# A quantised feed-forward as last stage: turning the second half's silus in other banks, with maxima by pairs of tiles and another order of the closing norms

## The edit

The second half's silus get banks 0, 1, 4 and 5 instead of 4 to 7. `turn_silu` does two tiles at a time: the second half's first pair (banks 0 and 1) is turned as soon as each silu is there, the second pair (banks 4 and 5) once VectorE has rounded the first half's tiles out of them. Both stand ahead of `turn_hidden(0)` in TensorE's order. The integers are turned into banks 2 and 3, the second products go to banks 6 and 7. The maxima are taken in two reductions of two tiles, each behind its own semaphore count. On VectorE the statistics of both halves come ahead of both closing parts of the norm; ScalarE's order is as it was.

```diff
-        xt_bank, h_bank, row_bank, turn_bank, y_bank = bank[0:2], bank[2:4], bank[4:8], bank[0:2], bank[2:4]
+        xt_bank, h_bank, turn_bank, y_bank = bank[0:2], bank[2:4], bank[2:4], bank[6:8]
+        row_bank = [bank[4:8], bank[0:2] + bank[4:6]]
+        row_pair = [[g.psum[:, 4:6, :], g.psum[:, 6:8, :]], [g.psum[:, 0:2, :], g.psum[:, 4:6, :]]]
...
-            def turn_silu(m):
+            def turn_silu(m, pair):
                 hf, c = m // CHUNKS, m % CHUNKS
                 pe.wait_ge(silu_ready, m + 1)
-                if hf and c == 0:
+                if hf and pair:
                     pe.wait_ge(big_dve, 1)
-                    pe.wait_ge(big_act, 2)
-                for t in range(N):
-                    ins = nc.tensor.transpose(row_bank[t][:, c * P:(c + 1) * P], act_cols[:, hf, c, t * P:(t + 1) * P], g.ident[:])
+                for t in (2 * pair, 2 * pair + 1):
+                    ins = nc.tensor.transpose(row_bank[hf][t][:, c * P:(c + 1) * P], act_cols[:, hf, c, t * P:(t + 1) * P], g.ident[:])
                 if c == CHUNKS - 1:
                     ins.then_inc(g_psum, 1)
...
                     if hf:
                         pe.wait_ge(hqt_ready, pair + 1)
+                    elif not pair:
+                        pe.wait_ge(conv_ready, ITEMS)
...
                     pe.wait_ge(hqt_ready, 2 * hf + t // 2 + 1)
-                    if hf == 0 and t == 0:
-                        pe.wait_ge(conv_ready, ITEMS)
+                    if t == 0:
+                        pe.wait_ge(big_act, 2)
...
             for m in range(2, ITEMS):
                 first_product(m)
+                turn_silu(m - 2, 0)
                 if m - 2 < CHUNKS:
-                    turn_silu(m - 2)
+                    turn_silu(m - 2, 1)
+            for m in (ITEMS - 2, ITEMS - 1):
+                turn_silu(m, 0)
+            for m in range(CHUNKS, ITEMS):
+                turn_silu(m, 1)
             pe.wait_ge(const_done, 3)
             turn_hidden(0)
-            for m in range(CHUNKS, ITEMS):
-                turn_silu(m)
             second_product(0)
             turn_hidden(1)
             second_product(1)
...
             def round_rows(hf):
-                dve.wait_ge(g_psum, hf + 1)
-                steps.step(nc.vector.tensor_reduce(top2[:, cols(hf)], g.psum[:, 4:8, :], AX.X, ALU.max,
-                                                   apply_absolute_value=True))
+                for pair in range(2):
+                    dve.wait_ge(g_psum, 2 * hf + pair + 1)
+                    at = N * hf + 2 * pair
+                    steps.add(nc.vector.tensor_reduce(top2[:, at:at + 2], row_pair[hf][pair], AX.X, ALU.max,
+                                                      apply_absolute_value=True))
+                steps.settle()
...
-            round_rows(0)
-            round_rows(1)
+            for hf in range(2):
+                round_rows(hf)
             for hf in range(2):
                 rows(hf)
+            for hf in range(2):
                 finish(hf)
```

More of the change, by code:

```diff
@@ L2847, in round_rows @@
                     n = N * hf + t
-                    nc.scalar.activation(big[:, n, :], row_bank[t], ACT.Identity, scale=scale2[:, n:n + 1], bias=magic[:, 0:1])\
+                    nc.scalar.activation(big[:, n, :], row_bank[hf][t], ACT.Identity, scale=scale2[:, n:n + 1], bias=magic[:, 0:1])\
                         .then_inc(big_act, 1)
@@ L2922, in round_rows @@
                     n = N * hf + t
-                    ins = nc.vector.tensor_scalar(big[:, n, :], row_bank[t], scale2[:, n:n + 1], MAGIC, ALU.mult, ALU.add)
+                    ins = nc.vector.tensor_scalar(big[:, n, :], row_bank[hf][t], scale2[:, n:n + 1], MAGIC, ALU.mult, ALU.add)
                 ins.then_inc(big_dve, 1)
```

## The program it belongs to

```python
def act_quant(x):
    scale = 127.0 / jnp.clip(jnp.max(jnp.abs(x), axis=-1, keepdims=True), 1e-05)
    return jnp.clip(jnp.round(x * scale), -128, 127) / scale

def weight_quant(w):
    scale = 1.0 / jnp.clip(jnp.mean(jnp.abs(w)), 1e-05)
    return jnp.clip(jnp.round(w * scale), -1, 1) / scale

def bit_linear(x, w):                      # the forward value of it
    return jnp.einsum('bsd,hd->bsh', act_quant(x), weight_quant(w))

h = bit_linear(x, w1)                      # 128 -> 512
h = depthwise_conv1d(h.transpose(0, 2, 1), conv_w, conv_b)   # 3 taps over the sequence
h = jax.nn.silu(h.transpose(0, 2, 1))
x = _layernorm(x + bit_linear(h, w2))      # 512 -> 128
```

## Baseline

| | |
|---|---|
| median of 3 runs | 811.54 us (808.39 to 813.8) |
| the profiled execution | 808.25 us, span 806.5 us |
| busy in the span | PE 645.0 (80%), DVE 571.9 (71%), ACT 475.8 (59%) |
| first maxima of the last stage start | 757.12 us |
| last turn of silus ends | 788.57 us |
| last operation on ScalarE starts | 802.53 us |

### Its profile

The page is one execution under the profiler, slowest core; times in us unless marked ns, Lnnn a source line. Parts: engine busy times, 40 slices in busy tenths (PEclk is TensorE's granted clock), DMA queues, the critical chain, the costliest instruction groups (busy, mean ns, idle before and its releaser), DMA issues. The chain is left out here.

```text
span 806.5 us, 19865 instructions
## 1 busy us (share of the span) xinstructions
PE 645.0 (80%) x8112; PEld 468.4 (58%) x8112; DVE 571.9 (71%) x1238; ACT 475.8 (59%) x746; POOL 361.4 (45%) x344
## 2 busy tenths in 40 slices
PE   6996789999999786873689698979888944999343
PEld 2332467777777665543367588847787943455122
DVE  4897678777786465467579869369977647788586
ACT  4573578777786532882479663469845323566474
POOL 6597377667665440443569700038830001555000
PEclk9899699999999977986789999989989986799667
DMA  7464500000000000000000000000000004200000
GB/s 246 159 209 144 163 2 3 3 2 3 2 4 2 2 1 1 1 2 0 1 2 2 2 1 3 2 1 2 2 2 2 2 0 124 87 2 2 0 1 26
DMA packets 19770, 24.50 MB, mean 30 GB/s; under 512 B 4488, under 2 KB 15952, under 8 KB 19680
## 3 DMA queue, kind: packets, MB, share of 16 engines
q1 hardware_dynamic: 19248, 23.23, 9.1%
q10 hardware_dynamic: 432, 0.01, 0.0%
HBM read 20.54 MB, written 2.69 MB: 29 GB/s over the span
## 5 line engine op out<-in xcount | busy, mean ns | idle before, releaser
L678 POOL TENSOR_TENSOR probs_lo<-probs,probs_hi 128x768 f16<-128x768 f32 x64 | 105.1, 1644 | 59.8 <-ACT probs L872 54.6
L929 DVE TENSOR_REDUCE max_cols<-banks 128x2 f16<-128x768 f32 x64 | 61.5, 961 | 19.6 <-PE banks L759 19.4
L871 ACT ACTIVATE probs_hi<-banks 128x768 f16<-128x768 f32 x64 | 51.8, 810 | 25.5 <-PE banks L781 25.1
L872 ACT ACTIVATE probs<-banks 128x768 f32<-128x768 f32 x64 | 51.5, 805 | 0.0
L1711 POOL TENSOR_TENSOR g_diag_products<-g_probs,identity_two 128x512 f32<-128x512 f32 x32 | 40.7, 1272 | 21.4 <-ACT g_probs L2025 13.4
L2566 ACT ACTIVATE n_probs<-banks 128x1024 f32<-128x1024 f32 x32 | 32.7, 1023 | 29.4 <-PE banks L2492 29.3
L2427 POOL TENSOR_TENSOR n_max_diag<-n_identity_h,n_max_cols 128x512 f16<-128x512 f16 x32 | 33.3, 1040 | 36.5 <-DVE n_max_cols L2628 33.8
L1704 POOL TENSOR_TENSOR g_values_lo<-g_values,g_values_hi 128x512 f16<-128x512 f32 x16 | 18.0, 1126 | 66.7 <-DVE g_values L2139 66.7
L800 PE MATMUL banks<-values_hi,probs_hi 128*128 128x65 f16 x384 | 42.2, 195 | 6.7 <-DVE out_normal L946 3.8
L2628 DVE TENSOR_REDUCE n_max_cols<-banks 128x2 f32<-128x512 f32 x64 | 41.0, 683 | 8.4 <-PE banks L2468 8.3
L1820 PE MATMUL banks<-g_values_hi,g_probs_cols_hi 128*128 128x65 f16 (+1 forms) x384 | 41.6, 198 | 2.8 <-DVE g_probs_cols_lo L2150 2.2
(11 more groups left out here) (531 smaller groups left out, 2302.2 us busy)
## 6 DMA issues: line engine op xcount, KB each, us to landing
c_wide<-ssm_c_rows SPq DMA_DIRECT2D x8, 512.0 KB, 4.5
abs_z<-ssm_c_rows SPq DMA_DIRECT2D x4, 512.0 KB, 4.3
soft_tail<-ssm_c_rows SPq DMA_DIRECT2D x4, 512.0 KB, 4.2
w_all<-in_L_ffn_w_dram SPq DMA_DIRECT2D x2, 512.0 KB
narrow_parts<-nk_parts SPq DMA_DIRECT2D x6, 128.0 KB, 3.0
narrow_parts<-nq_parts SPq DMA_DIRECT2D x6, 128.0 KB, 2.4
nk_terms<-narrow_parts SPq DMA_DIRECT2D x2, 384.0 KB, 4.2
nq_terms<-narrow_parts SPq DMA_DIRECT2D x2, 384.0 KB, 4.0
```

The lines of the kernel that those rows point to most:

```text
L678: nc.gpsimd.tensor_tensor(flat(e_lo[n % 3][:]), flat(e[n % 2][:]), flat(e_hi[n % 3][:]), ALU.subtract)\
L871: nc.scalar.activation(e_hi[n % 3][:], banks_of(("unit", n))[:, :, 0:KEYS], ACT.Exp, scale=DK ** -0.5)
L872: nc.scalar.activation(e[n % 2][:], banks_of(("unit", n))[:, :, 0:KEYS], ACT.Exp, scale=DK ** -0.5)\
L929: nc.vector.tensor_reduce(max_col[n % 2][:].rearrange("p (h n) -> p h n", h=2)[:, :, 0], row_banks[:, :, 0:KEYS], AX.X, ALU.max, negate=Tr ...
```

## A guess before measuring

The prediction took the kernel to be bound by a chain alternating between VectorE, ScalarE and TensorE. Its terms summed to about 4.3 us off the end, 811.54 - 4.3 = 807.2 us, range 803.5 to 810.6.

## Measured

Faster: a run takes 0.75% less time than it did.

The changed kernel takes 805.83 us (median; 802.34 to 810.03), the kernel before, run beside it, 811.87 us (808.39 to 816.51). The ratio is 0.9925, with a 95% interval of 0.9904 to 0.9946: 6.0 us less, between 4.4 and 7.8.

A forecast was written before the change was run, and what follows sets the result against it.

The forecast's parts named there:

- The second maxima: VectorE, last stage: the second half's maxima, no longer waiting 4.55 us for silu turns, end at 786.5 instead of 790.95.
- A turn: TensorE, second half's silu turns: each takes 2.78/16 = 0.174 us, so the eight late ones end near 784.7.
- ScalarE was to pay part back: ScalarE, last stage: copies run until 787.65, so the second half's roundings start there against 791.61, 4.0 us earlier.
- The copies: Copies behind the second half's roundings: they wait for VectorE's turns first and gain nearly all of its 4.4 us.
- The closing order was to cancel: End of kernel: some 1.4 us gained at the first root's wait, offset by 0.88 and 0.45 us before the second root.
- The warning: Strongest way to slower: turns double, copies hold ScalarE 2 us more, stores 1.5 us apart queue; with bad clocks 812.5 us.

## Looking back

### Why the prediction came out right

The forecast was 807.2 us, 4.3 us less than before, within 1%; the kernel takes 805.83 us, 6.0 us less than the kernel run beside it (4.4 to 7.8), and 5.0 us less in the stage by the traces. The direction, the size class and the mechanism were right. That the sum came as near to the stage's 5.0 us is in part luck, since its errors lie on both sides: the turns in their new place cost ScalarE some 0.4 us that it did not count, and the last products, the closing order and the stretch behind the last rows gave 0.41, 0.29 and 0.29 us that it did not count either.

The main cause is that the second half's silu turns no longer stand between VectorE and its second maxima. Before, VectorE idled 4.55 us for them, because TensorE first turned the first half's integers and then all sixteen silu tiles, into banks that both engines had to leave first. After, it idles nothing there: eight turns are made during the taps, into banks 0 and 1, and the other eight run while VectorE finishes the first half's integers and takes the first pair's maxima. The last rows start 4.66 us earlier, counted from the first maxima of the stage. Its parts, by runs that undo or do one alone:

- silu turns ahead of the integer turns, alone in the kernel before: 1.54 us earlier;
- the early start taken out of the changed kernel: 1.97 us given back;
- the maxima of both pairs begun together in the changed kernel: 1.30 us given back;
- the closing order undone in the changed kernel: 0.47 us given back.

These are not shares of one sum (one part is done alone, three are undone, and they come to 5.3). As a row of steps they do add up: the last rows start 45.41 us after the first maxima before, 43.87 with TensorE's order alone, 42.72 with the banks, the split and the closing order as well but no early turns, and 40.75 with the whole change. None alone is the gain, and the closing order is the smallest.

Point by point:

- The second maxima were to end 4.4 us earlier (786.5 instead of 790.95): 4.07 measured. In the trace of the changed kernel the first half was already 0.29 us late (its roundings on ScalarE start 24.79 us after the first maxima, 24.50 before), so the term itself was right. In three variants of the changed kernel they start at 24.55 or 24.56, so most of the 0.29 is scatter between executions.
- A turn was to take 0.174 us: too low. The figure is an average over sixteen turns that stood behind other work of TensorE, with a granted clock of 0.68. In their new place they follow 3.53 us without a matmul, at a granted clock of 0.50, and take 0.243 us each. The integer turns and ScalarE's copies behind them shift with that.
- ScalarE was to pay part back, with its second roundings 4.0 us earlier: 3.29 measured, by 0.29 for the late first half and the rest for the slower turns. The mechanism is plain in the trace: ScalarE goes from the copies to the roundings without idling, while it waited 4.52 us for scales before.
- The copies were to gain nearly all of VectorE's 4.4 us: 3.96. The products behind the last copy then ended 4.37 us earlier: before, the last sixteen ran at a granted clock of 0.51 and ended 1.09 us behind the last copy, after at 1.00 and 0.68 us behind it. This the forecast did not have. It hangs on the clock: with the maxima begun together the last sixteen had 0.61 and 0.2 us of it was lost. The Trainium skill, in "TensorE: Matmul & The Clock Gate", section "What's actually happening", has the clock throttled by default and released by activity. The trace of the changed kernel agrees, with 0.50 in the turns behind the 3.53 us gap and 1.00 in the products behind 3.5 us of turns on end. Before, though, the last sixteen products too came directly behind sixteen turns and had 0.51; those turns had come out of a gap of 4.57 us.
- The closing order was to cancel (some 1.4 us gained at the wait for the first root, 0.88 and 0.45 us paid at the second): nearly, in the kernel before. From the end of the last product to the last rows on ScalarE it is 4.71 us there, and 4.42 with the new closing order alone: 0.29 us. In the changed kernel it is 4.42 us too, and 5.12 with the old closing order put back: 0.70 us (0.47 us counted from the first maxima, since that execution was 0.23 us ahead at the last product). The old order costs more there because the last products end further ahead of the first root, 0.84 us (794.64 and 795.48) where it was 0.42 us before (797.82 and 798.24), and in the old order the second half's residual stands behind that root. This is the mis-sized term: put at nothing, it is 0.29 us of the stage's 5.0. The wait hangs on one table load of 1.28 us ahead of the first root, which follows ScalarE's last copy. The Trainium skill, "ScalarE: Activation LUTs", section "What ACT_TABLE_LOAD costs", has about 1283 ns for the load, which the trace agrees with, and a drain to 2.66 us for a switch, which no row here shows: the root begins 0.02 us behind the load.
- The warning, that the two stores would queue when they come closer together, did not come true: from the end of the last rows on ScalarE to the end of the span it is 3.1 us before and 2.8 after, though the first half's rows now start 1.42 us ahead of the last ones instead of 3.84.

What stays open: the total gained 6.0 us and the stage 5.0. The interval of the total (4.4 to 7.8) holds both, and the start of the stage varies by 6.8 us between traces with the same code ahead of it, so nothing here says that the last microsecond is more than scatter. The kernel before, run again later, had medians of 810.96 and 810.78 us instead of 811.87; from these the changed kernel's 805.83 us is 5.1 and 5.0 us less, but it was not itself run again with them. Of the stage's 5.0, the 0.3 us behind the last rows are not explained either: the end is 2.8 us behind them in the four traces with the new banks and 3.1 to 3.4 in the four with the old ones. The closing order is not the reason, since it is 2.8 us with the old one put back as well.

### What to carry to other kernels

Where an engine idles for a block of work that waits for buffers, look at which part of that block has other buffers free already, start that part early, and split the consumer to match: here, with the early start taken away the last rows came 1.97 of the 4.66 us later again, and without the split 1.30. Price the moved work at the clock of its new place, after whatever gap TensorE has there, not at its old average. And compare a late stage from its own first instruction on: the two spans here say 1.8 us slower for a kernel that is 6.0 us faster.

### What was not expected of the hardware

- With identical code ahead of it, the last stage began anywhere between 757.1 and 763.9 us after the start of the span in eight traces. The order of these starts is that of the granted clock of the whole execution, from 0.899 in the earliest to 0.887 in the latest. The stage up to its last rows was equal to 0.01 us in two traces of the kernel before.
- The same sixteen fp32 turns took 2.78, 2.85 and 3.31 us in the same place of the same order, at a granted clock of 0.68, 0.67 and 0.57, and 3.64 and 3.65 us, at 0.50, where they came straight out of some 7 us without a matmul.
- The clock can fall while TensorE works. In the kernel before it was still 1.00 through the 4.57 us in which TensorE stood idle ahead of the second half's integer turns; it fell during these sixteen turns (0.88 from 794.0 to 794.5 us, 0.50 from 794.5 on), and the last sixteen products had 0.51.
